# Gated scan and differential attention: the gate's bias as a ScalarE operand, V in two banks, set-up and late q reordered

## The diff under test

- The gate's bias no longer goes through TensorE: the bf16 split on VectorE and the matmul L561 go, and ScalarE's gate tanh reads `half_b`, one value per partition.
- V alternates between two banks, and each odd step places one V before the second half's gate matmul and one at its end; each V gets a second, 16-wide filler.
- The attention branch of cond (X1) keeps one bank's spare columns, its maximum is not subtracted by an own instruction but given as the bias of the exp, and the exp also gives the sum; parts move from ScalarE to VectorE.
- The last q pair goes to bank 1, which is free after the last gate tanh, and three wide fillers before the last q go.
- In the set-up the second and third x loads are issued by ScalarE, VectorE copies `WhT` and `condT`, the turn of x for steps 4 and 5 comes later, and six fillers are put at t = 2 while six others go.

```diff
-    WARM_X, WARM_W, WARM_GATE, WARM_SETUP, WARM_STEP, WARM_TAIL = 24, 4, 4, 4, 1, 3
+    WARM_X, WARM_GATE, WARM_SETUP, WARM_EARLY, WARM_STEP, SMALL = 24, 2, 4, 6, 1, 16
...
-        ps_v = bank[5][:, 0:D + 1]
+        ps_v = [bank[n][:, 0:D + 1] for n in (5, 4, 2)]
...
-        ps_a1 = bank[4]
-        ps_q_first, ps_q_last = bank[4][:, 0:B], bank[1][:, 0:B]
-        ps_v_of = {T - 3: bank[4][:, 0:D + 1], T - 2: bank[0][:, 0:D + 1], T - 1: bank[7][:, 0:D + 1]}
+        ps_a1_q, ps_a1_k = bank[5][:, 2 * B:3 * B], bank[5][:, 3 * B:4 * B]
+        ps_a1_logits = bank[5][:, 2 * B:2 * B + T]
+        ps_q_first, ps_q_late, ps_q_last = bank[4][:, 2 * B:3 * B], bank[1][:, 0:PAIR * B], bank[3][:, 0:B]
...
+        def v_place(t):
+            return ps_v[2] if t == T - 1 else ps_v[t % 2]
...
+            for n in (1, 2):
+                t, steps = X_LOADS[n]
+                act.dma_start(x_nat[:, t:t + steps, :], x[:, t:t + steps, :]).then_inc(ld_x[n], DMA)
...
-                act.activation(ps_th[c], of_step(ps_u[c], t), ACT.Tanh, scale=0.5).then_inc(th_ready[c], 1)
+                act.activation(ps_th[c], of_step(ps_u[c], t), ACT.Tanh, bias=half_b, scale=0.5
+                               ).then_inc(th_ready[c], 1)
...
-                ps = ps_q_first if t == 0 else ps_q_last if t == T - 1 else ps_q[:, (t - 1) % PAIR * B:][:, 0:B]
+                pair = ps_q_late if t >= T - 3 else ps_q
+                ps = ps_q_last if t == T - 1 else pair[:, (t - 1) % PAIR * B:][:, 0:B]
...
-            act.activation(WhT[:, :], ps_w[1], ACT.Copy).then_inc(wT_ready, 1)
-            act.wait_ge(c_turned, 1)
-            act.activation(condT[:, :], ps_w[2], ACT.Copy).then_inc(condT_ready, 1)
...
+                if t == A1_STEP + 5:
                     act.wait_ge(a1_step, 2)
-                    act.activation(a1_e[:, :], a1_d[:, :], ACT.Exp, scale=SCALE).then_inc(a1_exp, 1)
+                    act.activation(a1_e[:, :], a1_x[:, :], ACT.Exp, bias=a1_st[:, 0:1], accum_out=a1_st[:, 1:2]
+                                   ).then_inc(a1_exp, 1)
...
-            dve.tensor_copy(b_parts[0:1, :], b_row[:, :]).then_inc(b_split, 1)
-            dve.wait_ge(b_split, 1)
-            dve.tensor_tensor(b_rest[:, 0, :], b_row[:, :], b_parts[0:1, :], ALU.subtract).then_inc(b_split, 1)
...
-            dve.wait_ge(b_split, 5)
-            dve.tensor_copy(b_parts[2 * QUAD:2 * QUAD + 1, :], b_rest[:, 1, :]).then_inc(b_split, 1)
-
+            dve.tensor_scalar(half_b, b_col, 0.5, None, ALU.mult).then_inc(b_halved, 1)
...
+            dve.wait_ge(w_turned, 2)
+            dve.tensor_copy(WhT[:, :], ps_w[1]).then_inc(wh_ready, 1)
+            dve.wait_ge(c_turned, 1)
+            dve.tensor_copy(condT[:, :], ps_w[2]).then_inc(condT_ready, 1)
...
-                if t == 0 and c == 0:
-                    pe.wait_ge(ones_made, 3)
-                    pe.wait_ge(b_split, 6)
-                pe.matmul(ps_u[c], b_parts[:, :], ones3[:, :], start=False, stop=False, skip_group_check=True)
 
             def gate_of_h(t, c):
                 if t == 0:
...
 
             def project_q(t, steps, ps):
                 x1_of(t + steps - 1)
-                if 1 <= t < T - 1:
-                    pe.wait_ge(q_kept, t)
+                if t == T - 1:
+                    pe.wait_ge(q_kept, T - 4)
+                elif t == T - 3:
+                    pe.wait_ge(th_ready[0], T)
+                elif t >= 1 + PAIR:
+                    pe.wait_ge(q_kept, t - 1)
...
-                elif t < T - 3:
-                    pe.wait_ge(v_kept, t)
+                elif t == T - 1:
+                    pe.wait_ge(th_ready[1], T)
+                elif t >= 2:
+                    pe.wait_ge(v_kept, t - 1)
+                if t == A1_STEP - V_LAG + 1:
+                    pe.wait_ge(a1_q_ready, 1)
+                if t == A1_STEP - V_LAG + 3:
+                    pe.wait_ge(a1_prod_ready, 1)
+                if t == A1_STEP - V_LAG + 5:
+                    pe.wait_ge(a1_step, 2)
                 if t < T - V_LAG:
-                    keep_warm(WARM_STEP, bank[5][:, 2 * P:3 * P])
-                pe.matmul(ps_v_of.get(t, ps_v), x1T[:, t, :], wv_sb[:, D:2 * D + 1], start=True, stop=True
+                    keep_warm(WARM_STEP, bank[5 - t % 2][:, 3 * P:4 * P])
+                    keep_warm(1, bank[5 - t % 2][:, 3 * P:4 * P], SMALL)
+                pe.matmul(v_place(t), x1T[:, t, :], wv_sb[:, D:2 * D + 1], start=True, stop=True
                           ).then_inc(v_done, 1)
...
-                elif t + PAIR + 1 < T:
+                elif 3 <= t < T - PAIR - 1:
                     turn_x(t + PAIR + 1)
+                if t % PAIR == 1 and t > V_LAG:
+                    project_v(t - V_LAG)
+                if t == A1_STEP:
+                    pe.wait_ge(ld_a1, 5 * DMA)
+                    pe.wait_ge(v_kept, A1_STEP - V_LAG)
+                    pe.matmul(ps_a1_q, wq1_sb[:, :], condT[:, :], start=True, stop=True).then_inc(a1_proj, 1)
+                if t == A1_STEP + 2:
+                    pe.wait_ge(v_kept, A1_STEP - V_LAG + 2)
+                    pe.matmul(ps_a1_k, wk1_sb[:, :], condT[:, :], start=True, stop=True).then_inc(a1_proj, 1)
+                if t == A1_STEP + 4:
+                    pe.wait_ge(a1_prod_ready, 1)
+                    pe.wait_ge(scale_made, 1)
+                    pe.wait_ge(v_kept, A1_STEP - V_LAG + 4)
+                    pe.matmul(ps_a1_logits, a1_prod[:, :], scale_tile[:, :], start=True, stop=True
+                              ).then_inc(a1_logits, 1)
+                gate_of_h(t, 1)
+
+                if t == 0:
+                    turn_x(PAIR)
+                    keep_warm(WARM_SETUP, bank[3])
+                    pe.wait_ge(ld_wv, DMA)
+                    pe.matmul(v_place(0)[:, 0:D], condT[:, :], wv_sb[:, 0:D], start=True, stop=True).then_inc(cv_done, 1)
+                if t % PAIR == 1 and t + 1 < T:
+                    gate_of_x(t + 1, 0)
                 if t == 1:
                     pe.wait_ge(ld_proj, 2 * DMA)
                     pe.transpose(ps_wqk[:, 0:D], wq2_sb[:, :], ident[:, :]).then_inc(wqk_turned, 1)
                     pe.transpose(ps_wqk[:, D:2 * D], wk2_sb[:, :], ident[:, :]).then_inc(wqk_turned, 1)
-                gate_of_h(t, 1)
-
-                if t == 0:
-                    turn_x(PAIR)
-                    keep_warm(WARM_SETUP, bank[3])
-                    pe.wait_ge(ld_wv, DMA)
-                    pe.matmul(ps_v[:, 0:D], condT[:, :], wv_sb[:, 0:D], start=True, stop=True).then_inc(cv_done, 1)
-                if t % PAIR == 1 and t + 1 < T:
-                    gate_of_x(t + 1, 0)
-                if t == 1:
+                    turn_x(2 * PAIR)
                     keep_warm(WARM_SETUP, bank[4])
+                if t == 2:
+                    pe.wait_ge(cv_ready, 1)
+                    keep_warm(WARM_EARLY, bank[5])
                 if t == 2:
                     pe.wait_ge(wqk_ready, 1)
                     pe.wait_ge(ld_cols, 3 * DMA)
...
                     project_q(0, 1, ps_q_first)
                 if t % PAIR == 0 and t >= Q_LAG + 1:
                     project_q(t - Q_LAG, PAIR, ps_q)
-                if t >= V_LAG:
-                    project_v(t - V_LAG)
-                if t == A1_STEP:
-                    pe.wait_ge(ld_a1, 5 * DMA)
-                    pe.wait_ge(qk_ready, 1)
-                    pe.matmul(ps_a1[:, 0:B], wq1_sb[:, :], condT[:, :], start=True, stop=True)
-                    pe.matmul(ps_a1[:, B:2 * B], wk1_sb[:, :], condT[:, :], start=True, stop=True
-                              ).then_inc(a1_proj, 1)
-                if t == A1_STEP + 2:
-                    pe.wait_ge(a1_prod_ready, 1)
-                    pe.matmul(ps_a1[:, 2 * B:2 * B + T], a1_prod[:, :], ones[:, 0:T], start=True, stop=True
-                              ).then_inc(a1_logits, 1)
-
-            project_v(T - 3)
-            project_q(T - 3, PAIR, ps_q)
+                if t == V_LAG:
+                    project_v(0)
+                if t % PAIR == 1 and t >= V_LAG:
+                    project_v(t - V_LAG + 1)
+
+            project_q(T - 3, PAIR, ps_q_late)
             project_v(T - 2)
-            pe.wait_ge(th_ready[CH - 1], T)
-            keep_warm(WARM_TAIL, bank[2], BANK)
-            pe.wait_ge(th_ready[0], T)
             project_q(T - 1, 1, ps_q_last)
             project_v(T - 1)
```

More of the change, by code:

```diff
@@ L74, in build_gated_scan_then_diff_attention @@
         order = sb("order", [P, GI, G])
-        ones = sb("ones", [P, PAIR * BC])
+        scale_tile = sb("scale_tile", [P, T])
         bk_wide = sb("bk_wide", [D, B])
-        ones3 = sb("ones3", [3 * QUAD, PAIR * BC], bf16)
         one = nc.const_aps.tensor(1.0, [P, BANK], bf16)
@@ L90, in build_gated_scan_then_diff_attention @@
         wk1_sb = sb("wk1_sb", [D, D])
-        cols = sb("cols", [D, 5])
-        leak_col, leak2_col, bq1_col, bk1_col, alpha_col = (cols[:, n:n + 1] for n in range(5))
+        cols = sb("cols", [D, 7])
```

(123 more changed lines are left out.)

## The program it belongs to

```python
# stage 1, over the 32 steps t
gate = sigmoid(h @ Wh.T + z_t @ Wz.T + b)
h    = tanh(h * (1 - leak_alpha) + gate * z_t)
x1   = x + all h                                  # h starts as cond, z = x
# stage 2, for each of the 128 sequences
Q1, K1 = cond @ Wq1 + bq1, cond @ Wk1 + bk1       # the same for all steps
Q2, K2 = x1 @ Wq2 + bq2,   x1 @ Wk2 + bk2
V      = concat(cond, x1) @ Wv + bv
A      = softmax(Q2 K2^T / sqrt(128)) - alpha * softmax(Q1 K1^T / sqrt(128))
out    = x1 + A @ V
```

## Where the time went without the edit

| what | value |
|---|---|
| time of three runs, median | 83.25 us (82.91 to 83.64) |
| the profiled execution | 83.18 us, span 81.4 us |
| granted TensorE clock, mean | 0.996 |
| busy: TensorE, VectorE, ScalarE, GpSimd | 73.8, 55.6, 48.5, 37.3 us |
| two steps in the steady part (chain, L583 at 37.78, 40.94, 44.09) | 3.16, 3.15 us |
| L561's share of the chain that ended last | 2.1% of 81.4 us, 32 matmuls |
| TensorE busy from 25 to 51 us | 25.98 of 26 us |
| ScalarE busy from 25 to 51 us | 20.71 of 26 us |

### One profiled run, no edit

How to read it: one execution, slowest core, us unless ns; L and a number is a source line. 1 busy time by engine, 2 the same in 40 slices (tenths; PEclk the granted TensorE clock), 3 DMA queues, 4 the chain that set the end, 5 groups by cost and what they waited for, 6 DMA issues and landing times.

```text
span 81.4 us, 2779 instructions
## 1 busy us (share of the span) xinstructions
PE 73.8 (91%) x989; PEld 63.5 (78%) x989; DVE 55.6 (68%) x269; ACT 48.5 (60%) x194; POOL 37.3 (46%) x92
## 2 busy tenths in 40 slices
PE   6998997699999999999999999999888979999920
PEld 6897996698988888888888888888666859778810
DVE  0365678388879898888788888978845988423130
ACT  4256566397776877877877888777742224550210
POOL 6902465426446554654555466456510298720000
PEclk9999999999999999999999999999999999999998
DMA  0579500111521431251161111111122300465565
GB/s 7 160 213 306 148 6 0 36 40 32 165 58 39 108 94 48 73 135 44 48 168 49 42 55 32 35 54 44 32 62 60 55 0 8 141 210 172 157 206 160
DMA packets 11583, 7.12 MB, mean 88 GB/s; under 512 B 1185, under 2 KB 10658, under 8 KB 11570
## 3 DMA queue, kind: packets, MB, share of 16 engines
q1 hardware_dynamic: 11330, 6.76, 29.2%
q0 software_dynamic: 96, 0.07, 0.6%
q10 hardware_dynamic: 144, 0.13, 0.5%
HBM read 2.76 MB, written 2.10 MB: 60 GB/s over the span
## 4 chain that ended last, share of the span: by engine, by line
PE 77%; DMA 4%; SPq 4%; DVE 4%; ACT 3%; issue 2%; DVEq 0%
PE bank L570 19%; PE bank L556 10%; PE bank L695 10%; PE bank L594 9%; PE bank L583 9%; PE bank L682 6%; DMA x_nat<-in_x_dram 4%; PE bank L549 4%; PE bank L674 4%; PE bank L535 3%; PE bank L561 2%; ACT q_all L312 2%; DVE gz L411 1%; DVE bank L416 1%; ACT hT L306 1%
## 5 line engine op out<-in xcount | busy, mean ns | idle before, releaser
L570 PE MATMUL bank<-hT,WhT 128*128 128x64 f32 x124 | 24.4, 278 | 0.2
L261 POOL TENSOR_TENSOR x1T<-zT,hT 128x128 f32<-128x128 f32 x31 | 14.2, 459 | 22.4 <-ACT hT L306 22.4
L570 PEld LDWEIGHTS bank<-hT,WhT 128*128 128x128 f32 x124 | 18.6, 190 | 4.0 <-ACT hT L306 2.4
L411 DVE SCALAR_TENSOR_TENSOR gz<-bank,zT 128x64 f32<-128x64 f32 x64 | 14.3, 224 | 7.4 <-ACT bank L301 5.4
L306 ACT ACTIVATE hT<-bank 128x64 f32<-128x64 f32 x64 | 14.4, 225 | 7.1 <-DVE bank L416 4.8
L301 ACT ACTIVATE bank<-bank 128x64 f32<-128x64 f32 x64 | 13.7, 214 | 6.6 <-PE bank L570 4.4
L312 ACT ACTIVATE q_all<-bank,qk_sb 128x128 f32<-128x128 f32 x32 | 15.1, 478 | 1.2 <-PE bank L583 1.2
L416 DVE TENSOR_TENSOR bank<-leak_h,gz 128x64 f32<-128x64 f32 x64 | 14.8, 231 | 1.1
L406 DVE TENSOR_TENSOR leak_h<-hT,leak_tile 128x64 f32<-128x64 f32 x62 | 14.9, 240 | 0.0
L256 POOL COPY x_by_group<-x1T 128x128 f32<-128x128 f32 x32 | 13.4, 418 | 2.9 <-DVE x1T L470 0.9
L556 PE MATMUL bank<-zT,WzT 128*128 128x128 f32 x64 | 14.3, 305 | 0.0
(11 more groups left out here) (92 smaller groups left out, 79.4 us busy)
## 6 DMA issues: line engine op xcount, KB each, us to landing
v_rows<-v_nat SPq DMA_DIRECT2D x32, 64.0 KB
x_nat<-in_x_dram SPq DMA_DIRECT2D x7, 256.0 KB, 3.2
out_dram<-x_nat SPq DMA_DIRECT2D x7, 256.0 KB, 2.5
x_nat<-in_x_dram SPq DMA_DIRECT2D x2, 128.0 KB, 2.8
out_dram<-x_nat SPq DMA_DIRECT2D x2, 128.0 KB, 2.4
W_sb<-in_L_cond_W_dram ACTq DMA_DIRECT2D x1, 128.0 KB, 2.9
wv_sb<-in_L_cond_Wv_dram SPq DMA_DIRECT2D x1, 128.0 KB, 2.9
wq_sb<-in_L_cond_Wq_dram SPq DMA_DIRECT2D x2, 64.0 KB, 3.0
```

Source lines behind the costliest of these rows:

```text
L261: pool.tensor_tensor(x1T[:, t, :], zT[:, t, :], hT[:, t, :], ALU.add).then_inc(x1_ready, 1)
L411: dve.scalar_tensor_tensor(out=half(gz, c), in0=ps_th[c], scalar=1.0, in1=half(zT[:, t, :], c), op0=ALU.add, op1=ALU.mult).then_inc(gz_rea ...
L570: pe.matmul(of_step(ps_u[c], t), WhT[:, :], half(last, c), start=False, stop=True, skip_group_check=True).then_inc(u_ready[c], 1)
```

## A guess before measuring

The scan would be bound by each half's circle, lengthened by the tanh's operand, and not by TensorE. 83.25 + 1.2 (scan) - 1.1 (end) - 0.2 (set-up) = 83.15, taken as 83.0 us for partly hidden operand cost; range 81.2 to 84.4.

## Measured

Run time went up by 14.5%.

The kernel became slower: 96.11 us (94.82 to 96.93 in four runs) against 83.37 us, a ratio of 1.145 with a 95% interval of 1.130 to 1.159. The profiled execution took 94.82 us, with a span of 92.9 us.

A forecast was written before the change was run, and what follows sets the result against it.

The forecast's parts named there:

- Two small fillers give part back: Scan, TensorE: two bias matmuls of 0.05 us each leave two steps; two small fillers return part, pair about 3.08 us.
- 3.16 - 0.10, yet 3.08: Scan: two steps of 3.16 us, less two bias matmuls of 0.05 us each, plus fillers, come to about 3.08 us.
- The operand costs 0.08 us in each step, so two steps take at least 3.24 us and the scan 1.2 us more: Gate's tanh on ScalarE: per-partition bias adds 0.08 us (0.28 to 0.36 in copies); pair 3.08 + 0.16, scan +1.2 us.
- The set-up gains 0.2 us: Set-up: the 0.30 us wait for x's second load goes, most returns through six fillers at t = 2: -0.2 us.
- The end gains 1.1 us, and the attention keeps it: End: last q follows x1 at once, scores begin near 60.6 instead of 61.68 us: -1.1 us, kept by the attention behind.

## Afterwards

### Why the prediction was wrong

The forecast was 83.0 us with a range of 81.2 to 84.4; it came to 96.11, and to 95.4 in the two runs from which the differences below are built. In short: the main cause is the order on TensorE. The sequences run as two halves whose steps alternate. V and its fillers, one of them only 16 columns wide, now stand before the second half's gate matmul, in the circle that sets the scan. They cost 0.45 of the 0.50 us that two steps became longer (3.66 instead of 3.16 us); with the narrow filler out and V back at the end of each step the kernel took 90.1 instead of 95.4 us. The second cause is the set-up, 3.2 us.

- **"Two small fillers give part back" of the two bias matmuls' 0.05 us each.** Mis-sized and decisive: the forecast's own numbers (3.16 - 0.10, yet 3.08) leave both fillers 0.02 us. The 16-wide filler also has only 16 columns of weights among neighbours with 128, and TensorE stops for 0.16 us before it. It cost 0.25 us for two steps, in the old order (83.2 to 86.6 us with it alone) as in the new (95.4 to 92.5 without it). With 128 columns of weights the same filler cost 0.05. "TensorEngine Tiling (Array Packing)" in the Trainium skill, Tiling Modes, says that "Changing tiling mode (not just tile) drains the TensorE"; the trace agrees, the wait was there with 16 columns and gone with 128.
- **The new place of V was not priced.** The forecast added up what goes on TensorE and what comes, and left V's place at nothing, without a reason. But a matmul ahead of the second half's gate is in that half's circle, behind it is in a gap. The second half's ready state waited 0.51 us for its load instead of 0.06, and its late gate tanh held up the first half's state tanh in ScalarE's order (input ready at 43.65, start at 44.02). With the narrow filler out, moving V and its wide filler back behind the gate gave 0.20 us for two steps (3.41 to 3.21 us) and 2.4 us in all (92.5 to 90.1 us).
- **The operand costs 0.08 us in each step, so two steps take at least 3.24 us and the scan 1.2 us more.** The size was near. The tanh takes 288 ns instead of 214; with the operand alone, and no bias matmul, two steps took 3.21 us and the scan 1.1 us more. The page "ScalarE: Activation LUTs" of the Trainium skill, What ACT_TABLE_LOAD costs, has about 93 ns for such an operand; the rows here show 74. But that kernel was 2.8 us slower as a whole (83.2 to 86.0), and 1.55 us of it lie between the first scores and the end, where the forecast saw no change; no run shows whether the operand is the cause there.
- **The set-up gains 0.2 us.** The wrong sign: the first state came 2.87 us later. The forecast looked at the one wait that goes (x's second load) and not at what the earlier x loads delay. VectorE could use the bias and leak columns only at 6.18 and 7.36 us, and the copies of the turned weights, now on VectorE, stand behind them. TensorE, idle for 2.6 us, was then granted 0.53 of its clock from 9 to 12 us. With the x loads back on SyncE, beside the two changes above, the kernel took 86.9 instead of 90.1 us, and its first state came at 7.68 instead of 10.13 us.
- **The end gains 1.1 us, and the attention keeps it.** The first half held: the last state to the first scores took 1.77 instead of 2.64 us, -0.87. The second did not: scores to the end took 1.62 us more, with stops of TensorE of 1.26 and 0.35 us instead of one of 0.58, which is 1.03 of the 1.62.

Three parts taken back one after another gave 2.9 (filler), 2.4 (V's place) and 3.2 us (x's loads), and the operand put alone into the kernel before cost 2.8 us: 11.3 of the 12.0 us. What stays open is why TensorE stops in the attention: those stops are 0 to 2.4 us, differ between kernels, and no run here isolated them. The attention branch of cond and the two banks had no run of their own, and V's new place none in the kernel before. With the filler, V and the x loads as before, scan and start are within 0.2 and 0.4 us of the kernel that has the operand alone, so little is left for them there. From the first scores to the end the kernel with all three taken back took 22.26 us, the one with the operand alone 21.27 and the kernel before 19.72, and this is not explained.

### What to carry to other kernels

In a recurrence of two interleaved halves, do not only add up an engine's work: take each new instruction's place in the order and ask whether a ready state waits behind it. Give a filler its neighbours' shape (here the narrow one took 0.25 us where it stood, the one with full weights 0.06), and place it where the engine waits anyway. When a load is moved ahead, look at what lands later for it, and at who waits in the same engine's order behind that.

### What the runs showed of the hardware

- A matmul with narrow weights among wide ones costs far more than its columns. Where it stands, 128x16 between 128x128 took 0.25 us in the old order (wide filler's load to V's 0.31 instead of 0.06 us) and in the new (to the gate's 0.58 instead of 0.33), with full weights and the same 16 columns 0.06 us (0.39). The trace before had such a wait already: where the first load of 128x32 scores follows 128x128 matmuls, TensorE waits 0.17 us for nothing that the profile shows.

```profile
64.67 0.65 PEld L674 LDWEIGHTS bank<-x_by_group,q_all 128*32 128x32 f32 x64 [0.17 <-issue]
```

- VectorE went on with the bias column of 0.5 KB 4.5 us after its issue (6.18 - 1.65) when another engine issued 384 KB of x from 1.20 us on, and 3.4 us after it (5.02 - 1.65) when it did not; in the kernel with the operand alone, where it is issued first after x's first load, 2.4 us (3.60 - 1.19). A small load is not a quick one.
- The stops of TensorE in the attention sit at a place in the program and not at a time: in the two kernels that differ in x's loads alone they come after the same tenth matmul of the third group of scores (0.44 and 0.72 us) and after the same fifth matmul of the outputs (1.06 and 1.07 us), though the one is there 4 us later. In the kernel before with the narrow filler there was none. Their cause was not tested.
